# Latent attention: key tables loaded one stage earlier, five of eight query pairs made inside the unit loop

**Trace summary.** One profiled execution on the slowest core, in us unless ns is written; L12 is line 12 of the kernel. 1 busy time (PEld: TensorE's weight loads), 2 busy tenths in 40 slices (PEclk: granted clock), 3 DMA queues, 4 the chain that ended last, 5 costly groups with the idle time before them and its releaser, 6 DMA issues. The chain is left out here.

```text
span 758.3 us, 16533 instructions; the slowest of 8 cores (739.4 to 758.3 us)
## 1 busy us (share of the span) xinstructions
PE 664.3 (88%) x6856; PEld 510.1 (67%) x6856; DVE 435.9 (57%) x889; ACT 323.8 (43%) x741; POOL 176.8 (23%) x165
## 2 busy tenths in 40 slices
PE   4968899888988889898968699999999997968998
PEld 3856787767867787687956356555657884645675
DVE  1896778687987777753632666666662224342111
ACT  3924644255415733242212666666662214252121
POOL 1040008200550028100430233333331002132121
PEclk9979999999999999996988999999999999889999
DMA  7340110303020303141019200000000790001700
GB/s 207 102 136 2 46 70 1 114 4 114 1 114 2 104 2 106 52 154 53 1 40 372 74 1 1 2 1 1 2 1 1 254 423 14 1 1 50 262 1 7
DMA packets 13129, 54.85 MB, mean 72 GB/s; under 512 B 2496, under 2 KB 7232, under 8 KB 8832
## 3 DMA queue, kind: packets, MB, share of 16 engines
q1 hardware_dynamic: 12624, 53.45, 20.1%
q10 hardware_dynamic: 432, 0.34, 0.2%
HBM read 53.61 MB, written 0.13 MB: 71 GB/s over the span
## 5 line engine op out<-in xcount | busy, mean ns | idle before, releaser
L1729 POOL TENSOR_SCALAR room<-room 128x1601 f32<-128x1601 f32 x32 | 51.2, 1601 | 128.3 <-DVE room L1718 128.3
L1697 DVE TENSOR_REDUCE room<-bank 128x1 f32<-128x800 f32 x64 | 60.5, 987 | 8.7 <-PE bank L1556 8.4
L765 PE MATMUL bank<-xnT,pool 128*128 128x256 f32 x256 | 62.9, 400 | 1.8 <-DVE dn_AT L1255 1.8
L1180 POOL TENSOR_TENSOR dn_R<-dn_vp,dn_ks 128x512 f32<-128x512 f32 x8 | 10.0, 1269 | 232.3 <-DVE dn_ks L1338 232.3
L1556 PE MATMUL bank<-room 64*128 64x400 f32 (+1 forms) x256 | 55.6, 539 | 3.5 <-ACT room L1650 2.6
L765 PEld LDWEIGHTS bank<-xnT,pool 128*128 128x128 f32 x256 | 49.2, 199 | 11.0 <-issue 3.1
L1650 ACT ACTIVATE room<-bank,room 128x800 f32<-128x800 f32 x32 | 29.7, 929 | 53.2 <-DVE room L1700 53.2
L1017 ACT ACTIVATE pool<-bank 128x512 f32<-128x512 f32 x32 | 18.5, 592 | 78.9 <-PE bank L765 65.9
L1584 PE MATMUL bank<-pool,room 128*64 128x256 f32 (+1 forms) x364 | 45.5, 386 | 2.4 <-ACT room L1665 2.4
L1571 PE MATMUL bank<-ident,room 128*128 128x128 f32 x384 | 47.1, 273 | 0.0
L1571 PEld LDWEIGHTS bank<-ident,room 128*128 128x128 f32 x384 | 44.5, 145 | 0.1
(11 more groups left out here) (305 smaller groups left out, 1433.1 us busy)
## 6 DMA issues: line engine op xcount, KB each, us to landing
pool<-in_m_w SPq DMA_DIRECT2D x12, 1152.0 KB, 9.3
pool<-in_dn_w SPq DMA_DIRECT2D x3, 2048.0 KB, 9.3
pool<-in_mla_tall SPq DMA_DIRECT2D x8, 704.0 KB, 5.4
room<-in_m_w SPq DMA_DIRECT2D x4, 1152.0 KB, 29.1
pool<-in_dn_wz SPq DMA_DIRECT2D x4, 1024.0 KB, 9.0
dn_wo<-in_dn_wo SPq DMA_DIRECT2D x4, 1024.0 KB, 5.1
pool<-in_dn_w SPq DMA_DIRECT2D x2, 1024.0 KB, 13.4
pool<-in_mla_low SPq DMA_DIRECT2D x8, 224.0 KB, 3.7
```

Of the source, the lines that this page charges most:

```text
L765: last = nc.tensor.matmul(m.bank[:, bank, SEQ * a:SEQ * a + SEQ], w[:, k, 2 * hf + a, HW * ch:HW * ch + HW], m.xnT[:, k, :], start=(k == 0 ...
L1697: nc.vector.tensor_reduce(nh[:, u % 2, half:half + 1], m.bank[:, 2 * half:2 * half + 2, 0:width], mybir.AxisListType.XY, ALU.max, negate=T ...
L1729: nc.gpsimd.tensor_scalar(prob[:, u % 2, :], prob[:, u % 2, :], rec[:, u % 2:u % 2 + 1], 1.0, ALU.mult, ALU.mult).then_inc(s_pn, 1)
```

**Timings so far.**

| | before |
|---|---|
| time, median of 3 runs (us) | 764.93 (761.08 to 765.54) |
| the profiled execution's own time (us) | 760.38 |
| its span on the slowest core, core 2 (us) | 758.3 |
| spans of the eight cores (us) | 739.4 to 758.3 |
| PE busy (us) | 664.3 (88%) |
| DVE busy (us) | 435.9 (57%) |
| ACT busy (us) | 323.8 (43%) |
| POOL busy (us) | 176.8 (23%) |

**Task.**

```python
kv_rope = kv_c * cos[None] + _rotate_half(kv_c) * sin[None]
q_r = jnp.einsum('bshq,hqr->bhsr', q_big, W_qr)
k_r = jnp.einsum('bld,hdr->bhlr', kv_rope, W_kr)
scores = jnp.einsum('bhsr,bhlr->bhsl', q_r, k_r)
attn = jax.nn.softmax(scores, axis=-1)
ctx_c = jnp.einsum('bhsl,bld->bhsd', attn, kv_rope)
...
x = x + _L0_attn_ref(_layernorm(x, axis=-1), ...)
x = x + _L0_xattn_ref(_layernorm(x, axis=-1), ctx_512, ...)
```

**Patch.** The load of the key tables moves from the start of the latent attention's block to the end of the delta rule's block, behind the seventh step of the folding, into the part of the pool that the fold weights of two slots have left. Three pairs of queries are made ahead of the loop; the turning of the keys and the other five pairs go into the loop's first five units, on PE after the unit's scores, with their copies on ACT after the unit's exponentials. The copy of the turned keys (DVE) goes into the first unit. The second half's key copy moves from ACT to POOL.

```diff
@@ -651,6 +651,7 @@
                 for i in range(fold.SLOTS, fold.PAIRS):
                     sp.wait_ge(fold.s_b, i - 2)
                     fold.load(sp, i)
+                fold.load_tables(sp)
             @block.tensor
             def _(pe):
@@ -1382,6 +1383,7 @@
 PAIRS = HEADS // 2
 LOW = CQ + 2 * L + KW
 TALL = 2 * (KW + D + L + D)
+TABLE = (CONTEXT + 1) // 2
 class LatentFold:
@@ -1403,6 +1405,14 @@
         self.s_a, self.s_b, self.read_a, self.read_b, self.s_zero = (
             m.sem(f"fold_{n}") for n in ("a", "b", "read_a", "read_b", "zero"))
         self.s_w = [m.sem(f"fold_w{n}") for n in range(self.SLOTS)]
+        self.tables = parts[0][:, 0:4 * TABLE].rearrange("p (a n) -> p a n", a=4)
+        self.tables_loaded = nc.alloc_semaphore(name="mla_tables_loaded")
+        assert 4 * TABLE <= at
+
+    def load_tables(self, eng):
+
+        eng.wait_ge(self.s_b, PAIRS - 1)
+        eng.dma_start(self.tables, self.d["mla_turned"]).then_inc(self.tables_loaded, 16)
     def low_part(self, at, width, i):
         return self.low[i % self.SLOTS][:, at:at + width]
@@ -1498,53 +1508,57 @@
     FULL = [range(4 * n, 4 * n + 4) for n in range(LT // 4)]
     assert len(FULL) == 3 and LT == 13
     SLICES = [range(0, 4), range(4, 7), range(7, 10), range(10, LT)]
-    (s_kin, s_kc, s_ks, s_kt, s_kh, s_tt, s_tk, s_q, s_qc,
+    (s_kc, s_ks, s_kt, s_kh, s_tt, s_tk, s_q, s_qc,
      s_sc, s_nh, s_nm, s_ex, s_tot, s_rc, s_pn, s_tr, s_pa, s_pd, s_pv, s_ctc, s_y, s_x) = (
         m.sem(f"mla_{n}") for n in (
-            "kin kc ks kt kh tt tk q qc "
+            "kc ks kt kh tt tk q qc "
             "sc nh nm ex tot rc pn tr pa pd pv ctc y x").split())
     at = 0
     parts = {}
     for name, dims in (("rot", (LEN,)), ("prob", (2, LEN)), ("q2", (HEADS, SEQ)), ("kv", (LT, L)), ("nh", (2, 2)), ("nm", (2,)),
-                       ("ss", (2, 3)), ("tot", (2,)), ("rec", (2,)), ("turned", (4, (LEN + 1) // 2)), ("cT", (PAIRS, SEQ))):
+                       ("ss", (2, 3)), ("tot", (2,)), ("rec", (2,)), ("cT", (PAIRS, SEQ))):
         parts[name] = room.part(at, *dims)
         at += math.prod(dims)
     assert at <= LATENT_END
-    rot, prob, q2, kv, nh, nm, ss, tot, rec, turned, cT = parts.values()
-    key, cosT, sw, sinT = (turned[:, n] for n in range(4))
+    rot, prob, q2, kv, nh, nm, ss, tot, rec, cT = parts.values()
+    key, cosT, sw, sinT = (fold.tables[:, n] for n in range(4))
     wfold, wouts = fold.wfold, fold.wouts
     HALF = (LEN + 1) // 2
     halves = [(slice(0, L), 0), (slice(L, 2 * L), LEN - HALF)]
     PT = pool.t[:, 0:2 * LT * PER * P].rearrange("p (b l n) -> p b l n", b=2, l=LT)
     assert 2 * LT * PER * P <= sum(POOL.values()) - POOL["wz"]
-    def sync(sp):
-        sp.dma_start(turned, d["mla_turned"]).then_inc(s_kin, 16)
+    EARLY_PAIRS = 3
+    QUERY_BANKS = [4, 5, 4, 5] + [7] * (PAIRS - 4)
     def finished(sp):
         sp.wait_ge(s_y, C)
     def tensor(pe):
-        for n in range(PAIRS):
-            if n >= 2:
-                pe.wait_ge(s_qc, n - 1)
+        def queries(n):
+            bank = QUERY_BANKS[n]
+            if bank == 7:
+                pe.wait_ge(s_tk, 1)
+            if bank in QUERY_BANKS[:n]:
+                pe.wait_ge(s_qc, n - QUERY_BANKS[:n][::-1].index(bank))
             for h in range(2):
                 for k in range(KD):
-                    last = nc.tensor.matmul(m.bank[:, 4 + n % 2, SEQ * h:SEQ * h + SEQ],
+                    last = nc.tensor.matmul(m.bank[:, bank, SEQ * h:SEQ * h + SEQ],
                                             wfold[:, n, k, h].rearrange("p a n -> p (a n)"), m.xnT[:, k, :],
                                             start=(k == 0), stop=(k == KD - 1))
             last.then_inc(s_q, 1)
-            if n == PAIRS - 2:
-                pe.wait_ge(s_kt, 1)
-                pe.wait_ge(s_kh, 2)
-                for lt in range(LT):
-                    k = min(P, LEN - P * lt)
-                    last = nc.tensor.transpose(m.bank[0:k, 6 + lt // 8, L * (lt % 8):L * (lt % 8) + L],
-                                               rot[0:L, P * lt:P * lt + k], m.ident[0:L, 0, 0:L])
-                last.then_inc(s_tt, 1)
-        pe.wait_ge(s_qc, PAIRS)
+
+        def turned_keys():
+            for lt in range(LT):
+                k = min(P, LEN - P * lt)
+                last = nc.tensor.transpose(m.bank[0:k, 6 + lt // 8, L * (lt % 8):L * (lt % 8) + L],
+                                           rot[0:L, P * lt:P * lt + k], m.ident[0:L, 0, 0:L])
+            last.then_inc(s_tt, 1)
+        for n in range(EARLY_PAIRS):
+            queries(n)
+        pe.wait_ge(s_kt, 1)
         pe.wait_ge(s_kh, 2)
-        pe.wait_ge(s_tk, 1)
+        pe.wait_ge(s_qc, 1)
         def scores(u):
             head, t = u // C, u % C
@@ -1557,6 +1571,9 @@
                                      rot[rows, at:at + width], start=True, stop=True).then_inc(s_sc, 1)
         def transposes(v):
+            if v == 0:
+                pe.wait_ge(s_qc, EARLY_PAIRS + 1)
+                pe.wait_ge(s_tk, 1)
             pe.wait_ge(s_pn, v + 1)
             if v:
                 pe.wait_ge(s_pa, 2 * v)
@@ -1578,6 +1595,8 @@
                 pe.wait_ge(s_pd, 2 * PER * (p + 1))
                 if p:
                     pe.wait_ge(s_ctc, p)
+                else:
+                    pe.wait_ge(s_qc, PAIRS)
             for lt in tiles:
                 k = min(P, LEN - P * lt)
                 for h in range(2):
@@ -1609,6 +1628,10 @@
         for u in range(UNITS + 1):
             if u < UNITS:
                 scores(u)
+            if u == 0:
+                turned_keys()
+            if EARLY_PAIRS + u < PAIRS:
+                queries(EARLY_PAIRS + u)
             if u > PER:
                 context((u - PER - 1) // PER, SLICES[(u - PER - 1) % PER])
             if u == UNITS:
@@ -1628,16 +1651,18 @@
         nxt.turn(pe, 0)
     def scalar(act):
-        for n in range(PAIRS):
-            if n == PAIRS // 2:
-                act.wait_ge(s_kt, 1)
-                nc.scalar.activation(rot[0:L, HALF:LEN], rot[L:2 * L, HALF:LEN], ACT.Copy).then_inc(s_kh, 1)
+        def query_copy(n):
             act.wait_ge(s_q, n + 1)
             nc.scalar.activation(q2[:, 2 * n:2 * n + 2, :],
-                                 m.bank[:, 4 + n % 2, :].rearrange("p (h n) -> p h n", h=2),
+                                 m.bank[:, QUERY_BANKS[n], :].rearrange("p (h n) -> p h n", h=2),
                                  ACT.Copy).then_inc(s_qc, 1)
+        for n in range(EARLY_PAIRS):
+            query_copy(n)
+
         def copy(v, n):
             act.wait_ge(s_tr, 4 * v + n + 2)
+            if v == PER:
+                act.wait_ge(s_q, PAIRS)
             nc.scalar.activation(PT[:, v // PER % 2, 4 * n:4 * n + 4, P * (v % PER):P * (v % PER) + P],
                                  m.bank[:, 4 + (n + 1) % 3, :].rearrange("p (a t) -> p a t", a=4),
                                  ACT.Copy).then_inc(s_pa, 1)
@@ -1653,6 +1678,8 @@
                                      ACT.Exp, bias=bias, accum_out=ss[:, u % 2, 1:2]).then_inc(s_ex, 1)
                 nc.scalar.activation(prob[:, u % 2, MID:LEN], m.bank[:, 3, 1:WIDE],
                                      ACT.Exp, bias=bias, accum_out=ss[:, u % 2, 2:3]).then_inc(s_ex, 1)
+            if EARLY_PAIRS + u < PAIRS:
+                query_copy(EARLY_PAIRS + u)
             if u:
                 v = u - 1
                 if v >= 2 * PER:
@@ -1672,7 +1699,7 @@
     def vector(dve):
         t = nc.vector
-        dve.wait_ge(s_kin, 16)
+        dve.wait_ge(fold.tables_loaded, 16)
         t.tensor_tensor(key[:], key[:], cosT[:], ALU.mult).then_inc(s_kc, 1)
         t.tensor_tensor(sw[:], sw[:], sinT[:], ALU.mult).then_inc(s_ks, 1)
         dve.wait_ge(s_kc, 1)
@@ -1682,12 +1709,13 @@
         last.then_inc(s_kt, 1)
         dve.wait_ge(s_kt, 1)
         t.tensor_copy(rot[L:2 * L, 0:LEN - HALF], rot[0:L, 0:LEN - HALF]).then_inc(s_kh, 1)
-        dve.wait_ge(s_tt, 1)
-        nc.vector.tensor_copy(kv[:, 0:8, 0:L], m.bank[:, 6, :].rearrange("p (a n) -> p a n", a=8))
-        nc.vector.tensor_copy(kv[:, 8:LT - 1, 0:L],
-                              m.bank[:, 7, 0:L * (LT - 9)].rearrange("p (a n) -> p a n", n=L))
-        nc.vector.tensor_copy(kv[0:LAST, LT - 1, 0:L],
-                              m.bank[0:LAST, 7, L * (LT - 9):L * (LT - 8)]).then_inc(s_tk, 1)
+        def kept_keys():
+            dve.wait_ge(s_tt, 1)
+            nc.vector.tensor_copy(kv[:, 0:8, 0:L], m.bank[:, 6, :].rearrange("p (a n) -> p a n", a=8))
+            nc.vector.tensor_copy(kv[:, 8:LT - 1, 0:L],
+                                  m.bank[:, 7, 0:L * (LT - 9)].rearrange("p (a n) -> p a n", n=L))
+            nc.vector.tensor_copy(kv[0:LAST, LT - 1, 0:L],
+                                  m.bank[0:LAST, 7, L * (LT - 9):L * (LT - 8)]).then_inc(s_tk, 1)
         for u in range(UNITS + 1):
             if u < UNITS:
                 if u >= 2:
```

(10 more changed lines are left out.)

**Outcome.** Run time went down by 1.4%.

The kernel takes 752.87 us after the change (median of 4 runs, 751.09 to 753.14) against 764.32 us before (4 runs, 761.08 to 765.54). The ratio is 0.9859, with a 95% interval of 0.9822 to 0.9896: 10.8 us faster, by the interval 7.9 to 13.6 us; the two medians lie 11.45 us apart. All ratios, and the medians given with the experiments, leave out executions in the chip's slower state, in which the cores of a die are granted less clock and any of these kernels takes some per cent longer.

What follows compares the result with a forecast made beforehand. The prediction took the stage before the first scores to be bound first by the key-table load, then by PE. 14.7 us saved minus 2.6 given back is 12.1, so 764.9 becomes 752.8 us, 8 times in 10 between 749.5 and 757.5.

Steps and rivals of the forecast that it cites:

- The load leaves the path: Ahead of the latent attention's stage: key-table load, issued after the seventh fold step, lands near 381 us, before the 393.7 us start.
- PE becomes the limit: Ahead of the first scores: the third query pair ends at 401.87 us, after rotation and copies near 399; scores begin near 401.9.
- 14.7 us saved ahead of the loop: First scores move from 416.6 to 401.9 us once load and five query pairs leave the path: 14.7 us saved.
- 2.6 us given back in the loop: Loop's first units: 0.4 us charged for each of five units plus 0.6 us for the first unit's extra order.
- PE's idle time pays most of a pair: In the loop, PE idles 1.14 us of a 4.59 us unit, so a 1.7 us pair is charged only 0.4 us.
- Nothing later absorbs it: After the stage: PE is 98% busy in the units that follow, so the net 12.1 us gain survives.
- The way to slower: In the loop, early queries wait for copies behind ScalarE's exponentials: 18.5 us lost, kernel 769 us; slower given 0.03.

**Why the prediction was right, and which of its terms were off.**

The forecast was 752.8 us, between 749.5 and 757.5; the kernel takes 752.87 us against 764.32 before, 10.8 us less by the ratio of the executions. The main cause of the 10.8 us is that two limits stood side by side ahead of the first scores and the change takes away both. One is the keys: the load lands 6.5 to 10.2 us into the stage, and rotation and copies add 5.4 us. The other is PE: eight query pairs, the key transposes and the last copy take 18.3 us. On the four cores with the slow load (19.9 to 22.9 us to the first scores) the two even stood one behind the other, the last two pairs waiting behind the key copies; on the other four it was 17.5 to 18.7 us. With the load moved alone the first scores came 18.3 us after the stage's start (19.3 before), with the queries moved alone 13.3 us, with both 8.0 us. Up to the transposes of the loop's eighth unit that is 1.0, 2.9 and 10.2 us gained on the median of eight cores.

Point by point:

- **The load leaves the path.** Right. It was to land 12.7 us before the stage starts and lands 14.8 us before; the rotation's wait is 0.0 us on every core, and the last delta round is no longer for it (20.0 us from the eighth fold step to the stage, in the change and with its load put back).
- **PE becomes the limit, first scores about 8.2 us after the start.** Right: 8.25 us on the slowest core, 8.0 on the median. The keys are ready 5.3 us after the start, as forecast. A bound for the new state was built from rows of the old one, three pairs at the pace they already had, and it held because nothing in those rows waited for the load.
- **14.7 us saved ahead of the loop.** Too much for the kernel as a whole. It was read from one core of the profile, the slowest, whose lead of 22.9 us was the longest of eight: there the load took 10.2 us, PE fell idle for 2.4 us, and its seventh pair ran at the lower clock (3.68 us at a granted 0.54, where a pair at full clock ends every 1.73). The median lead was 19.3 us, so the saving is 11.2 us on the median core. Reading the same line on the other cores would have shown it.
- **2.6 us given back in the loop.** Too much: 1.6 us (42.0 against 40.5 us, from the medians before rounding). Of this 0.6 us lies before the first unit's transposes, as forecast, and 0.30 us in each of the next three units. The forecast charged 0.4 us to five units on top of the 0.6, but two of the five pairs lie within that 0.6. On three cores the loop gave back less, or gained (41.3 to 42.6 us before): there PE, waiting in the first units, had run part of them at the lower clock, which it does on no core of the changed kernel. The reason given, PE's idle time pays most of a pair, is right: PE was idle for 1.14 of the 4.59 us, and with the late pairs' matmuls issued twice a unit grew from 4.89 to 6.61 us, the whole price, since that idle time was spent.
- **Nothing later absorbs it.** Right: from the eighth unit's transposes to the end all cores take 301 us, before and after.
- **The way to slower**, each pair waiting for a copy behind the exponentials, didn't happen. On the slowest core the copy out of a pair's bank ended at 417.81 us (417.21 + 0.60), and PE came to the next pair at 418.57; and when the late pairs were issued twice the unit followed PE's time.

So the mechanism was right, but that the number fits to 0.1 us is luck: 14.7 - 2.6 = 12.1 us came from two terms that were both too large, by 3.5 and 1.0 us on the median core, and their errors partly cancel. In the mean of the eight cores the terms are 11.4 and 1.1 us, which gives the stage's 10.3. What the slowest core gains may lie between the 10.2 us of the median core and the 13 us of a core with the longest lead (22.9 - 8.25 - 1.6); one profiled execution of each kernel doesn't show it.

**What to carry to other kernels.**

Ahead of a loop, write down each chain that ends at its first instruction, and what each would end at alone; the gain of a change is the distance to the next chain, and in the stage itself moving only one of two may bring a tenth of what moving both brings (1.0 and 10.2 us here; the slowest core's time, with an interval of 1.4 to 9.6 us for the one, can't show such a split). Work moved into a loop is cheap while it fills an engine's idle time and costs its full time from there on: 0.30 us a unit for the first copy of a pair, 1.72 us for the second. And read the term that carries the sum on every core, since the slowest core of one profile can be an extreme of just that term (22.9 us where the median was 19.3).

**What the runs showed of the hardware that was not expected.**

The same load of 1602 KB took two times. In the kernel before it landed after 6.5 to 6.7 us on four cores and after 8.9 to 10.3 us on the other four, and in each couple of neighbours (0 and 1, 2 and 3, 4 and 5, 6 and 7) it was slow on the core whose stage starts later in its span, so, if the spans begin together, while the neighbour's loads were under way. With the load put back into the block it was so again in all four couples (6.6 to 7.3 us against 8.6 to 9.0). The core that is late is made later, and the slowest core sets the time. This isn't the whole story: asked for one stage earlier the load took 6.4 to 8.2 us, and one 8.0 us of these (core 4) fell, by the same reckoning, where its neighbour moved nothing. The Trainium skill's page HBM Reference, section Specifications (TRN2), says that the two cores of a domain share its bandwidth; the pattern of the couples agrees, though no run here shows which cores share one.

An idle stretch of PE costs more than itself. With the queries moved alone, PE on the slowest core ran 8.1 us at 0.50 of full speed (1.2 GHz) after 5.4 us idle, and eight score matmuls took 3.04 us where they take 1.62 at full speed. How much more varies: only two of the eight cores were slow for so long, and three that had been idle longer (6.8 to 7.0 us) were back at full speed with the first late pair. The Trainium skill's page TensorE: Matmul & The Clock Gate, Part 1, has it that the throttled state is the default and activity releases it. The rows here agree: 0.50 behind the idle stretch, and 0.96 in the busy one after it (415.4 to 430 us of that core).

With PE's waits filled, its clock also stayed up. In the kernel before, PE waited 2.59 us behind the first unit's exponentials, and on three of eight cores (four with the load moved alone) the granted clock then fell to 0.50, where eight score matmuls took 2.69 to 3.04 us. In the changed kernel PE was busy through these units, and on all eight cores the clock was 1.00 from the first scores to the eighth unit's transposes.
